# A new order of all steps, blank matmuls in the first batch, and an earlier load of a block's weight address

## The edit

The head, the loop text and the tail are replaced by new orders of the same steps. In the first batch, 49 matmuls of a tile of zeros (128 columns of weights, 512 columns moving) into a bank that is not read are put before the waits of seven TensorE steps. VectorE clears the tile of zeros, with a semaphore of its own, where GpSimd did. The read of a block's weight address stands in the step that transposes the block's rows, where it stood in the step of the up projection. The tail's new order is cut in the middle here.

```diff
 HEAD = """
-    A.qk A.v A.high A.low A.k_features A.q_features A.kv A.read A.normalize A.turn A.output A.apply A.pack A.high
-    A.low B.max0 B.max1 W A.qk B.max2 B.max3 B.max4 B.max5 A.v B.max6 B.max7 W A.k_features B.max8 B.max9
-    A.q_features B.max10 B.max11 B.max12 B.max13 B.max14 B.max15 A.kv B.shift A.read A.normalize B.unit0 B.unit1
-    A.turn B.unit2 A.high A.low A.output B.unit3 B.unit4 A.apply B.values0 B.unit5 B.values1 B.unit6 B.unit7
-    B.values2 B.unit8 B.unit9 A.pack B.values3 B.values4 B.unit10 B.unit11 C.router B.gather B.max0 B.max1 A.qk
-    B.max2 B.max3 A.v B.max4 B.values5 B.max5 C.earlier B.max6 B.max7 B.max8 B.max9 T.normalize B.max10 B.max11
-    A.k_features B.max12 B.max13 A.q_features B.max14 B.max15 A.kv B.shift A.read T.turn B.unit0 B.unit1 A.normalize
-    T.output A.turn B.unit2 B.unit3 A.output B.unit4 B.unit5 B.values0 T.apply A.apply B.values1 T.turn_x B.unit6
-    B.unit7 B.values2 B.unit8 B.unit9 A.pack T.logits C.route1 B.unit10 B.unit11 C.route2 B.gather A.high
+    A.high A.low A.qk A.v A.k_features A.q_features A.kv A.read A.normalize A.high A.low A.turn A.output A.apply
+    A.pack B.max0 B.max1 A.qk B.max2 B.max3 A.v B.max4 B.max5 B.max6 B.max7 B.max8 B.max9 W W A.k_features B.max10
+    A.q_features A.high B.max11 A.kv B.max12 B.max13 B.max14 B.max15 A.read B.shift A.normalize A.turn B.unit0
+    B.unit1 A.output B.unit2 B.unit3 B.values0 B.unit4 B.unit5 B.values1 B.unit6 A.apply B.unit7 B.values2 B.unit8
+    B.unit9 A.pack B.unit10 B.values3 B.values4 B.unit11 B.gather B.max0 B.max1 B.values5 B.max2 B.max3 A.qk B.max4
+    B.max5 A.v B.max6 B.max7 T.normalize B.max8 B.max9 W A.k_features A.low B.max10 B.max11 A.q_features T.turn
+    B.max12 B.max13 A.kv B.max14 B.max15 A.read B.shift A.normalize T.output A.turn B.unit0 B.unit1 A.output B.unit2
+    B.unit3 B.values0 T.apply C.router B.unit4 B.unit5 A.apply T.turn_x B.values1 C.earlier B.unit6
 """
 MAIN = """
-    B.values3 B.max0 B.max1 B.values4 C.route3 C.route4 C.route5 C.route6 C.route7 B.values5 B.max2 B.max3 A.qk
-    B.max4 C.rank B.max5 B.max6 C.place A.v B.max7 B.max8 W A.low A.k_features B.max9 B.max10 A.q_features B.max11
-    B.max12 T.normalize B.max13 A.kv B.max14 T.turn B.max15 A.read B.shift A.normalize T.output A.turn B.unit0
-    B.unit1 A.output B.unit2 B.unit3 T.apply B.values0 B.unit4 B.unit5 B.values1 B.unit6 A.apply B.unit7 T.turn_x
-    B.values2 B.unit8 B.unit9 A.pack B.unit10 T.logits B.unit11 C.route1 C.route2 B.gather A.high
+    B.unit7 B.values2 B.unit8 T.logits B.unit9 C.route1 C.route2 A.pack C.route3 C.route4 B.values3 C.route5
+    C.route6 B.values4 B.unit10 C.route7 B.unit11 B.gather B.max0 B.max1 C.rank C.place B.values5 B.max2 B.max3 A.qk
+    B.max4 B.max5 A.v B.max6 B.max7 T.normalize A.high B.max8 B.max9 W A.k_features T.turn B.max10 A.low B.max11
+    A.q_features B.max12 B.max13 A.kv B.max14 B.max15 A.read B.shift A.normalize T.output A.turn B.unit0 B.unit1
+    A.output T.apply B.unit2 B.unit3 B.values0 A.apply B.unit4 B.unit5 T.turn_x B.values1 B.unit6
 """
 TAIL = """
-    B.values3 B.max0 B.max1 B.values4 B.values5 C.scatter C.route3 C.route4 C.scatter B.max2 C.scatter B.max3
-    C.route5 C.route6 C.route7 A.qk B.max4 C.rank C.place B.max5 A.v B.max6 T.normalize C.scatter W A.k_features
-    B.max7 B.max8 A.low T.turn T.output B.max9 A.q_features B.max10 B.max11 C.scatter A.kv T.apply B.max12 B.max13
-    T.turn_x A.read B.max14 B.max15 T.logits A.normalize C.route1 C.route2 A.turn C.scatter B.shift C.route3
...
+    B.unit7 B.values2 B.unit8 T.logits B.unit9 C.route1 C.route2 A.pack B.unit10 C.scatter B.unit11 C.scatter
+    C.route3 B.values3 C.route4 B.values4 C.route5 C.route6 B.gather A.high C.route7 A.low B.max0 B.max1 C.rank
+    C.scatter C.scatter B.values5 B.max2 B.max3 C.place A.qk B.max4 T.normalize B.max5 B.max6 A.v T.turn B.max7
+    B.max8 T.output B.max9 B.max10 A.k_features B.max11 T.apply B.max12 A.q_features B.max13 B.max14 B.max15
+    T.turn_x A.kv B.shift T.logits C.route1 C.route2 C.route3 C.scatter A.read B.unit0 B.unit1 C.route4 C.route5
...
 
 
@@ -295,7 +294,7 @@
         high_weights, low_weights = sem("high_weights"), sem("low_weights")
         mask_in = sem("mask_in")
         tables_done = sem("tables_done")
-        zeroed = sem("zeroed")
+        zeroed, zero_ready = sem("zeroed"), sem("zero_ready")
         scattered = sem("scattered")
         earlier_ready = sem("earlier_ready")
         router_high, router_low = sem("router_high"), sem("router_low")
@@ -358,7 +357,7 @@
         y_ready = count("y_ready")
 
         shift_row = sem("shift_row")
-        PRESETS, VECTOR_PRESETS = 11, 3
+        PRESETS, VECTOR_PRESETS = 10, 3
 
         def max_banks(b):
 
@@ -446,7 +445,7 @@
             load_values(1, 1)
             load_mask_row(1, 1)
             sp.dma_start(tables_in[:], tables).then_inc(tables_done, 16)
-            sp.wait_ge(presets, PRESETS)
+            sp.wait_ge(zero_ready, 1)
             for e in EXPERT_LOADS[1]:
                 load_expert(e)
             for b in range(2, B):
@@ -479,8 +478,18 @@
 
         @block.tensor
         def _(pe):
+            blank = zero[:].bitcast(F16)
+
+            def blanks(b, n):
+
+                for _ in range(n if b == 0 else 0):
+                    nc.tensor.matmul(psc[0][:], blank[:, 0:128], blank, start=True, stop=True)
+
             def a_qk(b, p):
                 first = b == 0
+                if first:
+                    pe.wait_ge(zero_ready, 1)
+                blanks(b, 10)
                 pe.wait_ge(x_in.sem[p], x_in.at(b, p))
                 pe.wait_ge(qp_ready.sem, qp_ready.back(b))
                 for n in range(2):
@@ -501,6 +510,7 @@
                 mm.then_inc(v_mm.sem, 1)
 
             def a_k_features(b, p):
+                blanks(b, 14)
                 if b == 0:
                     pe.wait_ge(consts_in, 16)
                 pe.wait_ge(squares.sem, squares.at(b))
@@ -531,6 +541,7 @@
                 mm.then_inc(kv_mm.sem, 1)
 
             def a_read(b, p):
+                blanks(b, 3)
                 if b == 0:
                     pe.wait_ge(presets, PRESETS)
                 pe.wait_ge(bd_ready.sem, bd_ready.at(b))
@@ -550,12 +562,14 @@
                 mm.then_inc(aot_mm.sem, 1)
 
             def a_turn(b, p):
+                blanks(b, 3)
                 pe.wait_ge(an_ready.sem, an_ready.at(b))
                 for k in range(KT):
                     mm = nc.tensor.transpose(pa[1][:, k * T:(k + 1) * T], an[:, k * 128:k * 128 + 128], idn[0:T, 0:T])
                 mm.then_inc(ant_mm.sem, 1)
 
             def a_output(b, p):
+                blanks(b, 2)
                 if b == 0:
                     pe.wait_ge(tail_weights_in, 16)
                 pe.wait_ge(ant_ready.sem, ant_ready.at(b))
@@ -696,6 +711,9 @@
                 return where_weights[j]
 
             def s_turn_x(j, p):
+                if j == 0:
+                    pe.wait_ge(table.sem, table.at(0))
+                where_weights[j] = pe.value_load(where[0:1, 1, j:j + 1], min_val=0, max_val=(E - 1) * EW)
                 pe.wait_ge(block_in[j % NX_S], 16 * (j // NX_S + 1))
                 if j == 0:
                     pe.wait_ge(qp_ready.sem, qp_ready.at(B - 1))
@@ -708,8 +726,6 @@
             def s_up(j, p):
                 if j == 0:
                     pe.wait_ge(low_weights, E)
-                    pe.wait_ge(table.sem, table.at(0))
-                where_weights[j] = pe.value_load(where[0:1, 1, j:j + 1], min_val=0, max_val=(E - 1) * EW)
                 pe.wait_ge(xsl_ready.sem, xsl_ready.at(j))
                 if j < 2:
                     pe.wait_ge(nmrow_ready.sem, nmrow_ready.at(B - 2, j + 1))
@@ -1290,6 +1306,7 @@
                 return step
 
 
+            nc.vector.memset(zero[:], 0.0).then_inc(zero_ready, 1)
             nc.vector.memset(kp_all[96:128].bitcast(F32), 0.0).then_inc(vector_presets, 1)
             nc.vector.memset(ppv[:], 0.0).then_inc(vector_presets, 1)
             nc.vector.memset(v1[:, :, DH:V1], 1.0).then_inc(vector_presets, 1)
@@ -1405,7 +1422,7 @@
             for n, (ap, value) in enumerate((
                     (kf[96:128], 0.0), (x1[96:128], 0.0),
                     (mva[:], 1.0), (mvb[:], 1.0), (mvc[:], 1.0), (bd[:], 0.0), (mvs[:], 1.0), (ones_h[:], 1.0),
-                    (zero[:], 0.0), (qs[:, :, 96:128], 0.0),
+                    (qs[:, :, 96:128], 0.0),
                     (qs[:, :, 97:98], BIG))):
                 if n:
```

More of the change, by code:

```diff
@@ L102 @@
-    C.route7 U U V S.combine G G V V D H G U H S.finish S.gather U V D G S.combine G V U U H D H G V U U G H
-    S.finish G S.combine D D G D D S.finish G
+    B.unit7 B.values2 B.unit8 T.logits B.unit9 C.route1 C.route2 A.pack B.unit10 C.scatter B.unit11 C.scatter
+    C.route3 B.values3 C.route4 B.values4 C.route5 C.route6 B.gather A.high C.route7 A.low B.max0 B.max1 C.rank
```

(18 more changed lines are left out.)

## The computation

```python
x = _layernorm(x + _L0_attn_ref(x, Wq, bq, Wk, bk, Wv, bv, Wo, bo, orf))       # A: 16 heads, 64 features
x = _layernorm(x + _L0_xattn_ref(x, ctx, ctx, mask, fc_w, fc_b))               # B and T: 375 keys of a context
x = _layernorm(x + _L0_ffn_ref(x, router_w, up_proj, down_proj))               # C and S: 8 experts, 2 per row

# A, linear attention on features
feature_map(x, orf) = (exp(x @ orf.T / d_k ** 0.25 - sum(x * x) / (2 sqrt(d_k))) + EPS) / sqrt(m)
kv, ksum = einsum('nlm,nld->nmd', k, v), sum(k, axis=1)
out = einsum('nlm,nmd->nld', q, kv) / einsum('nlm,nm->nl', q, ksum);  out @ Wo.T + bo
# B, T: softmax attention, queries from x, keys and values are the context
attn = softmax(where(mask == 0, -inf, einsum('nhqd,nkhd->nhqk', q, k)) / sqrt(256))
einsum('nhqk,nkhd->nqhd', attn, v) @ fc_w.T + fc_b
# C, S: experts
scores, expert_idx = top_k(softmax(x @ router_w.T), 2)   # scores divided by their sum
h = einsum('nh,ehd->end', x, up_proj);  hidden = silu(h[..., :256]) * h[..., 256:]
out = sum over the two experts of score * (hidden @ down_proj)
```

## The kernel as it stood

| | |
|---|---|
| time, median of 3 runs | 325.69 us (324.51 to 326.87) |
| profiled execution | 325.74 us |
| span of its trace | 323.5 us |
| TensorE (PE) busy | 278.2 us, 86% of the span |
| VectorE (DVE) busy | 215.9 us, 67% |
| ScalarE (ACT) busy | 179.0 us, 55% |
| GpSimd (POOL) busy | 117.3 us, 36% |
| PE, tenths busy in 40 slices | 4663988999989989989989998689998998988782 |
| granted PE clock in the slices | 9895598999999999999999999779999999999998 |
| chain that ended last | PE 46%, issue 20%, DVE 19%, POOL 9%, ACT 3% |

### One profiled run, no edit

The page is one execution under the profiler, slowest core; times in us unless marked ns, Lnnn a source line. Parts: engine busy times, 40 slices in busy tenths (PEclk is TensorE's granted clock), DMA queues, the critical chain, the costliest instruction groups (busy, mean ns, idle before and its releaser), DMA issues.

```text
span 323.5 us, 8333 instructions
## 1 busy us (share of the span) xinstructions
PE 278.2 (86%) x2942; PEld 204.7 (63%) x2942; DVE 215.9 (67%) x581; ACT 179.0 (55%) x388; POOL 117.3 (36%) x168
## 2 busy tenths in 40 slices
PE   4663988999989989989989998689998998988782
PEld 4342756757667767767767765455666666887671
DVE  3503681483796796796796797826788464599985
ACT  1431627657875975876876864655444765431330
POOL 8431151213244153153253686500010000288762
PEclk9895598999999999999999999779999999999998
DMA  7539410069298087099282133121132211123111
GB/s 225 221 69 343 155 25 3 3 161 294 47 282 211 11 288 201 8 284 279 45 238 45 58 112 88 45 80 46 57 97 84 81 64 54 34 59 88 55 48 43
DMA packets 27737, 37.45 MB, mean 116 GB/s; under 512 B 3441, under 2 KB 23345, under 8 KB 27697
## 3 DMA queue, kind: packets, MB, share of 16 engines
q1 hardware_dynamic: 26290, 33.95, 35.4%
q0 software_dynamic: 1152, 2.75, 2.9%
q10 hardware_dynamic: 256, 0.23, 0.3%
HBM read 20.54 MB, written 11.73 MB: 100 GB/s over the span
## 4 chain that ended last, share of the span: by engine, by line
PE 46%; issue 20%; DVE 19%; POOL 9%; ACT 3%; DMA 1%; POOLq 0%; SPq 0%; DVEq 0%; ACTq 0%
DVE mx L1056 6%; PE pa L491 5%; PE ppv L613 4%; PE pu L590 4%; PE ps L626 4%; PE pu L721 3%; PE pa L563 2%; PE pa L540 2%; POOL grouped L1388 2%; PE pa L511 2%; DVE wex_l L1288 2%; PE pa L529 2%; PE pu L768 2%; PE pu L599 2%; PE pd L788 2%
## 5 line engine op out<-in xcount | busy, mean ns | idle before, releaser
L1056 DVE TENSOR_REDUCE mx<-pu 112x1 f32<-112x375 f32 x112 | 56.4, 540 | 8.1 <-PE pu L590 7.9
L884 ACT ACTIVATE pr<-ps 125x448 f32<-125x448 f32 x96 | 47.5, 544 | 10.4 <-PE ps L626 8.0
L590 PE MATMUL pu<-kp,qp 128*112 128x375 f16 x112 | 34.2, 356 | 6.5 <-DVE mx L1056 4.6
L626 PE MATMUL ps<-qp,kp 128*125 128x224 f16 x192 | 32.0, 279 | 2.2 <-ACT pr L884 1.8
L1328 POOL TENSOR_SCALAR kf<-kf 128x512 f32<-128x512 f32 x16 | 16.3, 1020 | 35.3 <-ACT kf L835 34.7
L626 PEld LDWEIGHTS ps<-qp,kp 128*125 128x125 f16 x192 | 20.6, 141 | 11.2 <-ACT pr L884 5.9
L590 PEld LDWEIGHTS pu<-kp,qp 128*112 128x112 f16 x112 | 14.1, 133 | 21.2 <-DVE mx L1056 14.8
L613 PE MATMUL ppv<-pr,vx 125*17 125x112 f32 x768 | 26.9, 272 | 0.0
L1376 POOL TENSOR_TENSOR hd_l<-hd,hd_h 128x224 f16<-128x224 f32 x16 | 10.3, 655 | 42.8 <-ACT hd_h L927 42.6
L1348 POOL TENSOR_TENSOR kc_l<-kc,kc_h 128x750 f16<-128x750 f32 x8 | 12.5, 1558 | 34.9 <-ACT kc_h L828 34.8
L491 PE MATMUL pa<-x_both_in,wqk 128*128 128x112 f32 x128 | 19.0, 312 | 4.4 <-DMA wqk<-in_w_q 4.4
(11 more groups left out here) (218 smaller groups left out, 701.9 us busy)
## 6 DMA issues: line engine op xcount, KB each, us to landing
grouped<-zero SPq DMA_DIRECT2D x9, 768.0 KB, 9.7
wex<-in_w_experts SPq DMA_DIRECT2D x8, 768.0 KB, 6.9
vx<-in_ctx_rows SPq DMA_DIRECT2D x8, 408.0 KB, 3.2
kc<-in_ctx_cols SPq DMA_DIRECT2D x8, 375.0 KB, 8.7
kp<-kc_h SPq DMA_DIRECT2D x64, 46.9 KB, 4.6
xb<-grouped SPq DMA_DIRECT2D x18, 128.0 KB, 2.0
grouped<-ys SPq DMA_DIRECT2D x18, 128.0 KB, 1.7
x_both_in<-in_x_both SPq DMA_DIRECT2D x8, 240.0 KB, 8.6
```

Of the source, the lines that this page charges most:

```text
L590: nc.tensor.matmul(max_banks(b)[h % 2][0:T, 0:S2], qp[:, p, h // 2, h % 2], kp[:, p, h // 2], start=True, stop=True).then_inc(max_mm.sem, 1)
L626: mm = nc.tensor.matmul(psc[u % 2][0:CH, n * 2 * T:(n + 1) * 2 * T], kp[:, p, 2 * q + n, c * CH:(c + 1) * CH], qp[:, p, 2 * q + n].rearran ...
L884: nc.scalar.activation(pr[:, u % NP], psc[u % 2][0:CH, 0:4 * T], ACT.Exp, scale=1.0 / 16.0).then_inc(p_ready.sem, 1)
L1056: nc.vector.tensor_reduce(mx[:, h:h + 1], max_banks(b)[h % 2][0:T, 0:S2], AX_X, ALU.max).then_inc(max_ready.sem, 1)
```

## Expected

The kernel was taken as bound by TensorE in its middle and by waits at both ends. Gains of 4 us at the start, 3 us behind the loop and 1 us in it sum to 8 us, so 318 us, between 310 and 325 us.

## On the chip

Slower: a run takes 1.8% more time than it did.

The changed kernel takes 333.09 us (median of 4 runs, 329.65 to 337.93) against 325.52 us before (median of 4, 324.51 to 326.87). The ratio is 1.0183, with a 95% interval of 1.0132 to 1.0233: slower by close to 2%.

A forecast was written before the change was run, and what follows sets the result against it.

The forecast's parts named there:

- 4 us at the start: First batch and second batch's projections: blanks keep the clock up, giving some 3 us, plus 1 us from slow groups before.
- 3 us behind the loop: After the loop: scatters placed around the last key split and more score work ahead recover 3 of 4.5 us lost.
- 1 us for the loop and the weight address: Loop over the batches: the new order's four passes and the earlier weight address read together gain 1 us.
- the sum: Whole kernel: gains of 4 us at the start, 3 us behind the loop and 1 us in it, 8 us together.
- a new order can give little there: Loop over the batches: TensorE is at nine tenths and full clock, so reordering gains little; 1 us allowed with weight address.
- other side: Slower case, 328 us: first-batch cast stall 3 us, half-clock blanks 4 us, badly packed end 3 us; slower by over 1%: 0.12.
- The scatters' stall: Behind the loop: GpSimd scatters run until past 189 us; TensorE loses 1.6 then 2.9 us from 190 to 210 us.

## Review

### Why the prediction was wrong

The forecast was 318 us, within 310 to 325 us, as a gain of 4 us at the start, 3 us behind the loop and 1 us for the loop and the weight address. The kernel took 333.09 us, against 325.52 us before.

**The main cause lies in the loop, where the sum had put a gain.** The new order puts GpSimd's split of the next batch's keys (1.61 us) between its key features and its query features. TensorE's read of the linear attention needs the query features and waits 1.4 to 1.5 us for them in five passes, 7.1 us in all. With that one step moved ahead of the key features, and nothing else, the kernel took 321.85 us. The five passes fell from 133.5 us (133.3 us in another execution of the same loop) to 121.9 us; the kernel before needed 122.4 us.

**The failing step was "a new order can give little there".** It looked only at what an order could win where TensorE is at nine tenths, and took that as a bound on both sides. (In the page before, an 8 stands in four of the loop's slices, so "at nine tenths" was nearly right and not fully.) A loop that is full has little room for a wait: with the clock held, the waits of 7.1 us in all cost 5.7 us. The order on GpSimd could have been read from the diff. The step's name stands between two steps that TensorE waits for, and the trace gave its length, 1.5 to 1.6 us. Nor did the new loop text win anything by itself: with the split moved, its four passes took 97.8 us, where the old text took 96.4 us, and only the pass before them, which belongs to the head, got shorter (24.1 against 26.0 us).

**About half of the loss is the clock and not the wait.** In four of the five passes the granted clock falls behind the wait, to 0.83 to 0.93 over stretches of 10 us. In three of them the read takes 1.51 to 1.76 us, not 0.99 us; in the other it takes 0.99 us, and the transposes behind it 1.63 us, not 0.95 us. With five blank matmuls in that wait the clock stayed at 1.00 in all five passes, these took 127.6 us and the kernel 325.73 us, while the query features came as late as before. So of the 11.6 us between 133.5 and 121.9 us, 5.9 us come from the clock and 5.7 us from the wait; by the ratios to the kernel before (1.0183, 1.0001 and 0.9848) it is 5.9 and 5.0 us. The Trainium skill, page "TensorE: Matmul & The Clock Gate", section "HAM oscillation — how this bites in real kernels", says that a wait which returns in every pass of a loop can make the matmuls behind it start at the low clock each time. The traces agree, in four passes of five: the low clock is there with the wait empty and gone with it filled.

**The same place of the split is cheap in the old order.** With only this step moved in the loop of the kernel before, it took 327.81 us, where that kernel itself took 326.5 us in the same series: the waits were 0.7 us at most and the clock held.

**The 4 us at the start were the right mechanism behind a wait that was seen and priced as unlikely.** The blanks did keep the clock up in the changed kernel: the second batch's projections took 1.78 us, not 3.40 us. But the second key cast, now ahead of ScalarE's copy of the turned rows, waited until the first keys' spread had landed, and TensorE lost 2.5 us there; without any blanks the kernel took 333.86 us, no measurable difference. Nor did all blanks fit into their gaps at full clock: the first ten took 4.23 us, and the first projections started at 5.25 us, where they had started at 4.36 us (at full clock they ended earlier even so, at 7.2 us and not at 8.1 us). With the split moved, the cast and its own split moved behind the first batch as well gave 318.74 us, 3.1 us less than without that (1.8 us by the ratios); and taking the blanks out of that kernel cost 3.45 us (322.19 us; 2.5 us by the ratios). This gain is not where the sum had put most of it: in the profile of the 318.74 us kernel the second batch's projections are at the lower clock again (3.44 us), and what is gained is the first batch's own time (first scores at 29.72 us, without blanks at 33.28 us). The prediction had named the cast's wait as part of its other side with 3 us, close to the 2.5 us, and left it out of the sum.

**The 3 us behind the loop came, with a wide spread.** From the eighth batch's projections to the end it takes 139.0 us before, 138.3 us in the profile of the changed kernel, and 134.1 to 137.9 us in the profiles of five variants with the same tail: 0.7 to 4.9 us less, with 3 us in the middle. The scatters' stall did get smaller: from 200 to 220 us in the changed kernel, which runs some 12 us later here, TensorE is idle for 2.65 us, where it was idle for 4.5 us from 190 to 210 us. Another wait stayed: TensorE waits 2.0 us before the last batch's packing, and waited 1.9 us there before. In both kernels a GpSimd step on the way to this packing is long beside VectorE's split of a weight (1.7 us): the low part of the packed rows took 2.11 us, not 0.67 us, in the changed kernel, and a step of the rows' normalization 1.60 us, not 0.26 us, in the one before. That this holds the packing up was read from the traces and not tried by a run.

What the earlier read of the weight address is worth was not run alone. In the traces the time that TensorE's blocks wait without a releaser goes from 1.3 us to 0.7 us, so it is small here.

The parts add up: with the split moved, the cast moved and the blanks kept, the change takes 318.74 us, near the 318 us that the sum gave. In the profile of that kernel the start is 3.7 us shorter than before, the five passes 0.5 us and the rest 4.2 us, against 4, 1 and 3 us in the sum. That profile is the fastest execution of its four (317.02 us), so parts that fit this well are in part luck. The error of the sum is, as far as the runs show, two steps that stand where TensorE waits for them, and that it put at nothing.

### What to carry to other kernels

When an order is changed, go through each engine's own list and look at what now stands directly in front of a step that the busiest engine waits for: a 1.6 us step in front of a 1.2 us one cost over 3% here, though GpSimd was busy for 35% of the span. On a loop that is full, a wait costs most of its length and, in most passes here, the slower clock behind it; moving the step is best (321.85 us), and filling the wait with useless matmuls gets much of it back (325.73 us). A gain at one place of a chain, such as a clock that is kept up, shows only when the next wait on that chain is out of the way: the same blanks gave nothing measurable with the cast's wait in place, and some 3 us without it.

### What was not expected of the hardware

Behind a wait of 1.4 to 1.5 us the granted clock fell in four of five passes, and behind one of 0.6 to 0.7 us in none of four; 1.24 us of blanks inside the wait kept it at 1.00. The length of one wait does not settle it: later in the same trace TensorE waits nearly as long for VectorE (1.34 us), and the granted clock is 1.00 from 200 to 220 us.

```profile
201.02 0.37 PE L605 MATMUL pu<-kp,qp 128*112 128x375 f16 x1 [1.34 <-DVE mx L1072]
```

VectorE and GpSimd hold each other up. In the second batch of the changed kernel VectorE splits two weights in a row, and GpSimd's two key features beside them took 3.51 us together (the first of them 2.81 us), where one took 0.62 us in the first batch. The timeline of the changed kernel:

```profile
40.08 3.41 DVE L1304 SCALAR_TENSOR_TENSOR wex_l<-wex,wex_h 128x1536 f16<-128x1536 f32 x2
...
41.16 3.51 POOL L1345 TENSOR_SCALAR kf<-kf 128x512 f32<-128x512 f32 x2 [9.99 <-ACT kf L851]
...
44.72 1.11 PE L539 MATMUL pa<-v,kf 112*64 112x17 f32 x32 [1.55 <-POOL kf L1345]
```

It works the other way too: a small VectorE product took 1.50 us beside GpSimd's key split, and 0.17 us in the kernel before:

```profile
198.04 1.51 POOL L1365 TENSOR_TENSOR kc_l<-kc,kc_h 128x750 f16<-128x750 f32 x1
...
198.08 1.50 DVE L1173 TENSOR_TENSOR row_part<-chosen,row_of 112x16 f32<-112x16 f32 x1
```

The Trainium skill, page "SBUF — State Buffer", section "Who interferes with whom", says that a VectorE instruction with two inputs in SBUF contends with a GpSimd instruction that reads SBUF, and that the one which comes second waits for all of the first. The second case agrees with it: the product began just after the key split and ended with it. The first goes further: the key feature began at 41.16 us, inside the first of the two weight splits, and lasted 2.81 us, past the end of the second, which had begun at 41.74 us. TensorE lost 1.55 us to it.
